# A graph layer pair on one core: register loads without checks, and an opening with the big matrix cleared in pieces and Q stored whole before P

## The diff under test

The register loads of VectorE and SyncE drop their bounds checks, and VectorE loads three bases at a time (one of sums, two of counts). In the opening, GpSimd's single clear of most of `C` becomes three pieces ahead and eight after the window keys are made; ScalarE clears 8000 columns, a DMA of zeros clears `sT`, and VectorE clears what is left at the end. The normalisation uses fused operations, the longer edge transfer is split into 64 rows and the rest, and the seven groups of Q are finished and stored before the seven of P. In the loop, VectorE makes the one-hot matrix of the sums (`onehots_s`) in the batch's own step and not one step ahead.

```diff
+        EARLY = [0, 8800, 14600, 20400, T0 - 8000, T0]
+        LATE = T0 - 8000
...
+        HALVES = [(h, n) for h in range(2) for n in range(7)]
...
-                sp.dma_start(nat[0:full, 1, :], e[P * BATCH:(P + full) * BATCH]...).then_inc(s_edges, 16)
+                for lo, hi in ((0, 64), (64, full)):
+                    sp.dma_start(nat[lo:hi, 1, :], e[(P + lo) * BATCH:(P + hi) * BATCH]...).then_inc(s_edges, 16)
...
-            sp.wait_ge(s_pq1, 4)
-            sp.wait_ge(s_pq2, 4)
-            store_table(q_tab, 0, 0, 16, s_qtab)
-            sp.wait_ge(s_pq1, 7)
-            sp.wait_ge(s_pq2, 7)
-            store_table(q_tab, 0, 16, BLOCKS, s_qtab)
             sp.wait_ge(s_idxd, 16)
             load_indices(0, 0)
             load_indices(1, 1)
+            sp.wait_ge(s_pq2, 4)
+            store_table(q_tab, 0, 0, 16, s_qtab)
+            sp.wait_ge(s_pq2, 7)
+            store_table(q_tab, 0, 16, BLOCKS, s_qtab)
+            sp.wait_ge(s_clear0, 1)
+            sp.dma_start(sT[0:80, :], C[0:80, 0:2 * SCOLS].bitcast(F32)).then_inc(s_clears, 16)
+            sp.wait_ge(s_pq2, 11)
             store_table(p_tab, 1, 0, 16, s_ptab)
+            sp.wait_ge(s_pq2, 14)
             store_table(p_tab, 1, 16, BLOCKS, s_ptab)
...
-                    tab[0:1, bass.ds(TABC * i + 4, 2)], (mybir.EngineType.SP,), min_val=0, max_val=NODES - 1)[1]
+                    tab[0:1, bass.ds(TABC * i + 4, 2)], (mybir.EngineType.SP,), min_val=0, max_val=NODES - 1,
+                    skip_runtime_bounds_check_because=CLAMPED)[1]
...
-            G.memset(C[:, 0:T0].bitcast(F32), 0.0).then_inc(s_clear0, 1)
-            g.wait_ge(s_evac, 7)
-            G.memset(sT[0:HID + 1, :], 0.0).then_inc(s_clear, 1)
-            g.wait_ge(s_evac, PQ_DONE)
-            G.memset(C[:, T0:T0 + 2 * SCOLS].bitcast(F32), 0.0).then_inc(s_clear, 1)
-            g.wait_ge(s_qtab, 32)
+            for n in range(2):
+                G.memset(C[:, EARLY[n]:EARLY[n + 1]].bitcast(F32), 0.0).then_inc(s_clear0, 1)
+            G.memset(C[:, EARLY[2]:EARLY[3]].bitcast(F32), 0.0).then_inc(s_clear0, 1)
+            g.wait_ge(s_keyN, 1)
+            step = (EARLY[4] - EARLY[3]) // 16 * 2
+            for n in range(8):
+                lo = EARLY[3] + n * step
+                G.memset(C[:, lo:(EARLY[4] if n == 7 else lo + step)].bitcast(F32), 0.0).then_inc(s_clear0, 1)
...
+            act.wait_ge(s_clear0, 1)
+            for n in range(2):
+                A.activation(C[:, LATE + 4000 * n:LATE + 4000 * (n + 1)].bitcast(F32), C[:, 0:4000].bitcast(F32), ACT.Copy).then_inc(s_clear1, 1)
...
-            center(x_sb, xc, sq)
-            V.tensor_scalar(stats[:, 1, :], stats[:, 0, :], 1.0 / FEAT, EPS, ALU.mult, ALU.add).then_inc(s_var, 1)
+            link(V.tensor_reduce(stats[:, 0, :], x_sb, AX.X, ALU.add))
+            link(V.scalar_tensor_tensor(out=xc, in0=wide(stats[:, 0, :]), scalar=-1.0 / FEAT, in1=x_sb, op0=ALU.mult, op1=ALU.add))
+            link(V.tensor_tensor(sq, xc, xc, ALU.mult))
+            link(V.tensor_reduce(stats[:, 0, :], sq, AX.X, ALU.add))
+            V.scalar_tensor_tensor(out=stats[:, 1, :], in0=stats[:, 0, :], scalar=1.0 / FEAT, in1=eps, op0=ALU.mult, op1=ALU.add).then_inc(s_var, 1)
...
-            link(V.tensor_tensor(hn, xc, stats[:, 3, :].unsqueeze(2).to_broadcast([P, BLOCKS, FEAT]), ALU.mult))
-            V.tensor_scalar(hn, hn, 0.0, None, ALU.max).then_inc(s_h, 1)
+            for lo, hi in ((0, 12), (12, BLOCKS)):
+                V.scalar_tensor_tensor(out=hn[:, lo:hi, :], in0=xc[:, lo:hi, :], scalar=0.0, in1=wide(stats[:, 3, lo:hi]),
+                                       op0=ALU.max, op1=ALU.mult).then_inc(s_h, 1)
...
+            for i, (h, n) in enumerate(HALVES):
+                dve.wait_ge(s_evac, PQ_AT + i + 1)
+                if i >= 2:
+                    dve.wait_ge(s_pq2, i - 1)
+                V.tensor_tensor(residue(i, len(groups(n))), half_of(banks[(PQ_AT + n) % 8], h, len(groups(n))), part(h, n, 0), ALU.subtract).then_inc(s_pqr, 1)
+                if i:
+                    third_part(i - 1)
+                if i == 7:
+                    dve.wait_ge(s_tab, 16)
+                    V.tensor_reduce(flags[:, 0:1], ...).then_inc(flag_set, 1)
+            third_part(13)
...
-            dve.wait_ge(s_evac, PRE)
-            dve.wait_ge(s_gen, 32)
-            V.memset(C[:, T0 + 2 * SCOLS:T1].bitcast(F32), 0.0).then_inc(s_clear, 1)
+            dve.wait_ge(s_evac, PRE + 7)
...
+            def bases_for(i):
+
+                if later(i, 2):
+                    sums, *counts = load_bases(TABC * (i - 1) - 1, 3)
+                    return (node(sums), *counts)
+                return (None, *load_bases(TABC * (i - 1), 2))
...
             def cleared():
-                dve.wait_ge(s_clear, 4)
-                dve.wait_ge(s_clear0, 1)
+                dve.wait_ge(s_gen, 32)
+                V.memset(C[:, T0:T1].bitcast(F32), 0.0).then_inc(s_clear, 1)
+                dve.wait_ge(s_clear, 2)
+                dve.wait_ge(s_clear0, 11)
...
                 if ahead:
                     onehots_p(i + 1, 1 - s, loads)
+                onehots_s(i, s)
+                if later(i, 1):
+                    base = bases_for(i)
                 if later(i, 2):
-                    add_sums(i - 2, base_of_sums(i - 2))
+                    add_sums(i - 2, base[0])
                 if ahead:
                     onehots_lo(i + 1, 1 - s)
                 if later(i, 1):
-                    base = bases_of_counts(i - 1)
-                    add_count(i - 1, 0, base[0])
+                    add_count(i - 1, 0, base[1])
                 if ahead:
                     onehots_c(i + 1, 1 - s, 0)
                     onehots_c(i + 1, 1 - s, 1)
                 if later(i, 1):
-                    add_count(i - 1, 1, base[1])
-                if ahead:
-                    onehots_s(i + 1, 1 - s)
+                    add_count(i - 1, 1, base[2])
```

More of the change, by code:

```diff
@@ L64, in build @@
         TABC = 8
+        CLAMPED = "the table's entries are made on the chip as minima with the last node"
         p_tab = dram("p_tab", (SCOLS, PARTS * HID), BF16)
@@ L186, in build @@
         pfl = r.take(4)
+        eps = r.take(BLOCKS)
         tabN = r.take(2 * TABC).bitcast(I32).rearrange("p (c k) -> p c k", c=2)
@@ L211, in build @@
         s_pool, scales_made = sem("s_pool"), sem("scales_made")
-        s_clear0, s_dcol = sem("s_clear0"), sem("s_dcol")
+        s_clear0, s_clear1, s_clears, s_dcol = sem("s_clear0"), sem("s_clear1"), sem("s_clears"), sem("s_dcol")
         s_pq1 = sem("s_pq1")
@@ L278, in build @@
                 [(a, c) for a in ("rel", "lo", "hi", "key", "dcol") for c in range(2)]
-        PQ_DONE = FILLS.index(("pq", 6)) + 1
         SRC_DONE = FILLS.index(("src", 1)) + 1
+        PQ_AT = FILLS.index(("pq", 0))
+        COLS_AT = FILLS.index(("rel", 0))
         PRE = len(FILLS)
+        HALVES = [(h, n) for h in range(2) for n in range(7)]
         NAT = {"src": srcf, "lo": floF, "hi": fhi, "key": keyF, "rel": relF, "dcol": dclF}
@@ L290, in wide, with part, half_of, residue @@
             return ap.unsqueeze(2).to_broadcast([P, ap.shape[1], FEAT])
[L292 to L298, removed]
+        def part(h, n, k):
+            return pq[:, h, 4 * n:4 * n + len(groups(n)), k, :]
+        def half_of(bank, h, k):
+            return bank.rearrange("p (b h f) -> p h b f", h=2, f=HID)[:, h, 0:k, :]
+        def residue(i, k):
+            return pqr[:, i % 2, 0:k * HID].rearrange("p (b f) -> p b f", f=HID)
         block = ctx.enter_context(nc.Block())
@@ L311, in _ @@
                 sp.dma_start(nat[:, 0, :], e[0:P * BATCH].rearrange("(p e) -> p e", e=BATCH)).then_inc(s_edges, 16)
-                sp.dma_start(nat[0:full, 1, :], e[P * BATCH:(P + full) * BATCH].rearrange("(p e) -> p e", e=BATCH)).then_inc(s_edges, 16)
+                for lo, hi in ((0, 64), (64, full)):
+                    sp.dma_start(nat[lo:hi, 1, :], e[(P + lo) * BATCH:(P + hi) * BATCH].rearrange("(p e) -> p e", e=BATCH)).then_inc(s_edges, 16)
                 sp.dma_start(nat[full:full + 1, 1, 0:TAIL], e[EDGES - TAIL:EDGES].rearrange("(p e) -> p e", p=1)).then_inc(s_edges, 16)
-            sp.wait_ge(s_edges, 96)
+            sp.wait_ge(s_edges, 128)
             sp.dma_start(dst_d[0:P, :], dN[:, 0, :]).then_inc(s_gen, 16)
@@ L463, in edges @@
             def edges():
+                g.wait_ge(s_qtab, 32)
                 for i in range(SLOTS):
@@ L532, in _, with first_part, second_part @@
             A.activation(stats[:, 2, :], stats[:, 1, :], ACT.Sqrt).then_inc(s_std, 1)
-            def second_part(n):
+            act.wait_ge(s_clear0, 1)
+            for n in range(2):
+                A.activation(C[:, LATE + 4000 * n:LATE + 4000 * (n + 1)].bitcast(F32), C[:, 0:4000].bitcast(F32), ACT.Copy).then_inc(s_clear1, 1)
+            def first_part(h, n):
                 k = len(groups(n))
-                act.wait_ge(s_pqr, n + 1)
```

(79 more changed lines are left out.)

## What the kernel has to compute

```python
edge_index = jnp.stack([src, dst])
h = jnp.maximum(_layernorm(x, axis=-1), 0.0)
x = x + _L0_gnn_ref(h, edge_index, edge_attr_4, W1, b1, W2, b2, W3, b3, W4, b4)
h = jnp.maximum(_layernorm(x, axis=-1), 0.0)
x = x + _L1_gnn_ref(h, edge_index)

# _L0_gnn_ref: j = src, i = dst
msg = jnp.concatenate([x_i, x_j - x_i], axis=-1)
h = jax.nn.relu(msg @ W1 + b1)
h = jax.nn.relu(h @ W2 + b2)
h = jax.nn.relu(h @ W3 + b3)
m = h @ W4 + b4
s = jax.ops.segment_sum(m, i_idx, num_segments=N_NODES)
cnt = jax.ops.segment_sum(jnp.ones((m.shape[0],)), i_idx, num_segments=N_NODES)
return s / jnp.maximum(cnt, 1.0)[:, None]

# _L1_gnn_ref: row = src, col = dst
w = jax.lax.rsqrt(deg[row] * deg[col])
for _ in range(10):
    out = jax.ops.segment_sum(w[:, None] * out[col], row, num_segments=n) * 0.9 + h * 0.1
return out / gamma
```

## Where the time went without the edit

| what | value |
|---|---|
| median of 3 runs | 1445.02 us (1440.16 to 1445.53) |
| the profiled execution's own time | 1447.25 us |
| its span in the profile | 1445.3 us |
| PE busy | 1305.7 us (90%) |
| DVE busy | 1005.4 us (70%) |
| POOL busy | 819.8 us (57%) |
| ACT busy | 619.5 us (43%) |
| POOL gathers, L460, x784 | 772.6 us, mean 986 ns |

### One profiled run, no edit

The page is one execution under the profiler, slowest core; times in us unless marked ns, Lnnn a source line. Parts: engine busy times, 40 slices in busy tenths (PEclk is TensorE's granted clock), DMA queues, the critical chain, the costliest instruction groups (busy, mean ns, idle before and its releaser), DMA issues.

```text
span 1445.3 us, 47338 instructions
## 1 busy us (share of the span) xinstructions
PE 1305.7 (90%) x15085; PEld 948.3 (66%) x15085; DVE 1005.4 (70%) x2680; ACT 619.5 (43%) x1068; POOL 819.8 (57%) x810
## 2 busy tenths in 40 slices
PE   1599999999999999999999999999987899999998
PEld 0466555555555655555555655555556899999998
DVE  9877777777767776767777767777756846676564
ACT  1655555555555555555555555555543800000000
POOL 6477777777777777777777777777742200000000
PEclk9599999999999999999999999999987999999999
DMA  2433333233333333323333333333320000000000
GB/s 47 121 66 64 63 62 63 62 63 63 62 62 62 62 62 62 62 62 62 63 62 62 63 62 62 63 62 62 62 34 12 0 3 3 4 4 3 4 3 14
DMA packets 132230, 70.18 MB, mean 49 GB/s; under 512 B 99692, under 2 KB 118771, under 8 KB 132158
## 3 DMA queue, kind: packets, MB, share of 16 engines
q0 software_dynamic: 25088, 38.59, 13.7%
q1 hardware_dynamic: 106306, 29.99, 9.6%
q10 hardware_dynamic: 764, 0.50, 0.1%
HBM read 64.73 MB, written 4.27 MB: 48 GB/s over the span
## 4 chain that ended last, share of the span: by engine, by line
POOL 31%; PE 25%; issue 16%; DMA 14%; DVE 6%; SPq 6%; ACT 1%; POOLq 0%; DVEq 0%; ACTq 0%
POOL work L460 31%; PE psum L1276 19%; DMA work<-q_tab,idx 8%; DMA idx<-idx_d 6%; SPq L363 5%; PE psum L1128 3%; PE psum L1247 2%; DVE stats L658 1%; DVE work L931 1%; ACT C L624 0%; DMA sT<-in_x 0%; SPq L330 0%; PE psum L1258 0%; PE psum L1155 0%; DVE work L719 0%
## 5 line engine op out<-in xcount | busy, mean ns | idle before, releaser
L460 POOL DMA_INDIRECT work<-q_tab,idx x784 | 772.6, 986 | 245.1 <-issue 222.2
L581 ACT ACTIVATE work<-psum 128x500 bf16<-128x500 f32 x392 | 230.1, 587 | 144.6 <-DVE C L810 71.8
L1276 PE MATMUL psum<-sT,C 128*128 128x96 bf16 x6250 | 272.9, 208 | 11.3 <-DVE sT L1016 6.5
L1276 PEld LDWEIGHTS psum<-sT,C 128*128 128x128 bf16 x6250 | 272.2, 99 | 12.0 <-DVE sT L1016 6.8
L810 DVE TENSOR_TENSOR C<-work,C 128x500 bf16 x392 | 168.8, 431 | 142.9 <-issue 136.2
L794 DVE TENSOR_SCALAR work<-iota_c,key 128x500 bf16<-128x500 f16 x784 | 245.2, 375 | 0.0
L1178 PE MATMUL psum<-work 128*128 128x500 bf16 x784 | 239.7, 373 | 0.0
L1155 PE MATMUL psum<-work,w2s 64*128 64x512 f32 x392 | 221.9, 646 | 0.0
L1128 PE MATMUL psum<-identb,work 128*64 128x128 bf16 x2352 | 169.0, 222 | 55.4 <-DMA work<-q_tab,idx 52.2
L1128 PEld LDWEIGHTS psum<-identb,work 128*64 128x64 bf16 x2352 | 138.8, 110 | 104.4 <-DMA work<-q_tab,idx 104.2
L1169 PEld LDWEIGHTS psum<-work 128*65 128x65 f32 x1568 | 108.1, 139 | 149.2 <-issue 148.6
(11 more groups left out here) (149 smaller groups left out, 1001.5 us busy)
## 6 DMA issues: line engine op xcount, KB each, us to landing
work<-rel_d SPq DMA_DIRECT2D x196, 96.0 KB
work<-q_tab,idx POOLq DMA_INDIRECT x784
work<-p_tab SPq DMA_DIRECT2D x392, 12.0 KB
idx<-idx_d SPq DMA_DIRECT2D x196, 2.0 KB
q_tab<-work SPq DMA_DIRECT2D x1, 768.0 KB, 4.9
p_tab<-work SPq DMA_DIRECT2D x1, 768.0 KB, 6.0
q_tab<-work SPq DMA_DIRECT2D x1, 432.0 KB, 4.4
p_tab<-work SPq DMA_DIRECT2D x1, 432.0 KB, 7.3
```

Of the source, the lines that this page charges most:

```text
L460: G.indirect_dma_start(out=gat[:, q, j, :, :].rearrange("p k f -> p (k f)"), out_offset=None, in_=q_tab, in_offset=bass.IndirectOffsetOnAx ...
L581: A.activation(cst[:, u, :], CP[u][:, 0:PCOLS], ACT.Copy).then_inc(cst_made[u], 1)
L1276: last = T.matmul(banks[n][:, o:o + 3 * FEAT], C[:, b * PITCH + m * P:b * PITCH + (m + 1) * P], y3[tp][:, b, :, :].rearrange("p k f -> p ( ...
```

## Expected

The prediction took GpSimd's indirect gathers to bound the edge loop for most of its time, with TensorE close behind. The loop gave nothing, the opening some 15 us: 1445 - 15 = 1430 us, range 1418 to 1438.

## Measured

The edit saved 1.0% of the run time.

The changed kernel takes 1429.45 us (median of 6 runs, 1425.17 to 1434.14) against 1442.16 us before (6 runs, 1438.97 to 1445.53). The ratio is 0.990, 95% interval 0.987 to 0.992: 12.7 us faster, where 15 were forecast. The profiled execution's span fell from 1445.3 to 1432.2 us.

A forecast was written before the change was run, and what follows sets the result against it.

The forecast's parts named there:

- The loop would give nothing: Edge loop: GpSimd's gathers, started about every 1.25 us, set the pace, so dropping VectorE's and SyncE's bounds checks gains nothing.
- The new opening would give 15 us of the whole time: Opening: earlier gathers and slot releases start batch 5's gathers some 15 us earlier, taking 1445 to 1430 us.
- How the opening would change: Opening: about 18 us stall removed, edge lists earlier, first gather near 35 us, batch 1's one-hot matrix near 59 us.
- Not all of the gain at the first gather would arrive: Loop start: four batches fill the gather slots, batch 5 waits for batch 1; some 15 of 21 us remain.
- TensorE has the spare time to follow: Loop, from batch 5: TensorE, busy 294.9 of 310 us, can keep up with gathers starting some 15 us earlier.
- The risk named: Loop: a new VectorE order stretching each of 784 gathers by 30 ns costs 24 us, giving 1454 us; slower 0.04.
- The new register loads: Edge loop: loads without bounds checks on VectorE and SyncE free engines that do not set the pace; given nothing.
- What comes after the edge loop: After the last gather: the prediction states no change there and gives it no term in the sum.

## Looking back

### Why the prediction was right in its number and wrong in where the time came from

The forecast was 15 us, and 12.7 were measured, in the range. The steps one by one:

**The loop would give nothing, since VectorE and SyncE do not set its pace. Wrong, and this is the main cause of the outcome.** GpSimd does set the pace, one gather after another, but VectorE sets how long a gather takes. A gather that starts while VectorE is inside certain instructions is stretched until that instruction ends: this fits all 257 gathers that were stretched in the loop before the change, and all 137 after, within 0.03 us. (With a clear put into VectorE's row, the wait lasted over several instructions.) The moved one-hot matrix of the sums shifts VectorE's step against the gathers, so that its 128x512 comparison (0.69 us) hardly ever falls on a gather's start: between 120 and 1040 us, 93 gathers were stretched behind it by 18.9 us before, 3 by 0.8 us after. With that matrix alone put back to its old place, the changed kernel takes 0.998 of the old one's time instead of 0.990: the gain is nearly gone, though the opening and the loads are the new ones. The same matrix moved beside the new opening and the old loads takes the ratio from 1.002 to 0.979.

**The new opening would give 15 us of the whole time. It gives none by itself.** With the new opening and the old loop the ratio is 1.002. Its lead of 11 us at the 49th gather was lost again to stretched gathers, 42.6 us of stretch in the loop against 29.3 before; why the same loop stretches them more behind the new opening is open. With the new loop in the old opening the ratio is 0.993, with both 0.990. The intervals of these two overlap, so the opening's own share in the changed kernel is not settled; in the profiled executions the last gather starts 7.9 us earlier with it (1050.2 against 1058.2 us).

**How the opening would change. Right.** VectorE's tiny scaling stalled for 18.27 us beside GpSimd's long clear; in a fused form on the features it takes 0.99. Edge lists before 9.84 instead of 19.69 us, first gather at 32.61 instead of 56.65 us (forecast 35), batch 1's one-hot matrix at 58.91 (forecast 59), the last clear 6.99 us (forecast 7.0). The Trainium skill, SBUF — State Buffer, section "Who interferes with whom", says that VectorE's tensor-scalar operations can enter modes that use the port pair shared with GpSimd and then one side blocks fully; by that rule, the trace agrees: the 25-column operation ended with the clear.

**Not all of the gain at the first gather would arrive, since gather slots come free only as batches leave TensorE. Right, but the loss was larger than put.** The forecast kept 15 of 21 us, from batch 5's gathers on. These did start 17.7 us earlier, but the lead fell to 9.7 us by batch 8 and was 9.7 us at the 49th gather, of 24.0 at the first. The step that failed is that TensorE has the spare time to follow: batches 1 and 2 took 8.6 us each at a granted clock of 0.50 of full speed, against 4.7 for a batch at 1.00. Before, batch 1 began at 74.04 us and the clock was full from 76 us on, so that batch 2 began 5.5 us after batch 1 and batch 3 4.7 us after that. Of the 10.6 us of waits for indices, 6.7 go with this. The other 3.9, also missed, come from SyncE, which waited for P's table, now stored after Q, before it loaded the indices of batch 2. When the gathers of the changed kernel were held back by 15.2 us, the 49th gather came only 3.9 us later, and the last one started no later (1048.7 against 1050.2 us) because the loop happened to stretch its gathers less, by 16.3 us instead of 22.3. So most of an early first gather is lost again.

**The risk named, that a new VectorE order stretches the gathers. The right mechanism, with the wrong sign and chance.** It was the term that decided, and it came out in favour. Making the 128x512 comparison twice per batch stretched the gathers by 23.7 us more and turned 0.990 into 1.006, mostly since the original comparison moved onto the gathers' starts again (114 gathers behind it by 31.9 us, 21 by 6.0 us behind the extra one).

**The new register loads, the change's headline, were given nothing in the loop. They cost time.** In the new order, with the old loads put back (checked, two per batch, each right before its use), the kernel takes 0.979 of the time before, 1% less than with the new ones. Which of these three things does it, or whether SyncE's checks, put back with them, have a part in it, is open. The old loads left gaps of 0.70 to 0.82 us ahead of the counts' addition. Without them the addition falls on gathers' starts: 127 gathers stretched by 19.4 us, against 2 by 0.3 us with the gaps. In the old order the new loads gained 0.4% (0.998 against 1.002, intervals that meet at 1.000). The same edit helps or hurts by where it puts VectorE's work.

**What comes after the edge loop was taken as unchanged.** In the profiled executions it was 3.7 us longer, with a granted clock of 0.56 instead of 0.73 in the 40 us after the gathers end. Whether the change causes that is open, and the clock alone does not explain it: with the gathers held back the clock was at half speed for 37.6 us there, and the end took 377.0 us against 378.3 before.

So two misses cancelled: the opening was given 15 us that it doesn't bring by itself, and the loop nothing. That the number fell in the range was luck.

### What to carry to other kernels

An engine that waits for nothing can still be slowed by another one: look at the spread of its instruction's duration (940 to 1422 ns here before the change, from 100 us on) and at which instruction of the neighbour runs when a long one starts, before giving edits of the neighbour a price of zero. Where GpSimd issues gathers back to back, the order of VectorE's work within a batch is a setting to be tried by itself, and taking time out of VectorE's step can make the kernel slower. A lead won in an opening must be followed to the end of the loop behind it; with the new opening and the old loop it was 11 us at the 49th gather and gone at the last.

### What the runs showed of the hardware that was not expected

- A gather is held up by what VectorE does shortly after the gather's start, and the wait ends with the end of a VectorE instruction: 0.23 us behind the rest of a 0.69 us comparison of two SBUF inputs, 0.16 us behind the rest of a 0.42 us addition. It is held mostly by an instruction that began before it: in the changed kernel 103 of 107 gathers behind an addition of the counts that had begun at least 0.06 us earlier, 24 of 191 behind one that began later. The Trainium skill, SBUF — State Buffer, section "Who interferes with whom", states that a VectorE instruction with two SBUF inputs contends with a GpSimd instruction that reads SBUF. These gathers read their indices from SBUF, and the trace agrees: before the change, 185 gathers (93 + 92) were stretched while one of the two instructions with two SBUF inputs ran, and 44 while the 128x500 scalar comparison did. So two SBUF inputs are not the only case: with the old loads put back beside the new order, 98 gathers were stretched by 8.4 us behind the scalar comparison. No gather was stretched behind the addition of the sums, which has one of its two inputs in PSUM (46 gathers before, 54 after had it running 0.13 us after their start).
- The wait can span several VectorE instructions: with a 0.68 us clear ahead of the 128x512 comparison in every batch, a gather of 0.94 us took 3.77 us, up to the end of the second addition of the counts, and the kernel 1.290 of the time before. In the opening of the old kernel a clear of 4.33 us left the gathers that started in it at 0.94 us. The same section says that an instruction with at most one SBUF input outside the two-port modes does not contend. The old opening agrees; the gathers that started in the 0.68 us clear do not, and there the measurement decides. Why the two clears differ, and why the wait ends with that addition, was not found out.
- 39 matrix products of no use did not bring the granted clock up for good in the opening: it was 0.67 of full speed from 50 to 70 us and 0.50 from 70 to 80. In the profiled execution TensorE then idled for 8.5 instead of 2.0 us on "issue" in its last loop; why is open.
